# The next image's loads moved from ScalarE's queue to SyncE's, and two transposes of attention scales moved later in TensorE's order

### What is the reference?

```python
qkv = x_flat @ W_qkv.T                                # 12 heads of 64
var_v = jnp.var(v, axis=-1, ddof=1, keepdims=True)
var_k = jnp.var(k, axis=-1, ddof=1, keepdims=True)
scores = var_v @ jnp.swapaxes(var_k, -2, -1) * scale  # N x N, rank 1
out = jax.nn.softmax(scores, axis=-1) @ v
out = out.reshape(B, N, C) @ W_proj.T + b_proj
x = x + conv_ref(_gn(x), W_qkv, W_proj, b_proj)       # layer 0
x = x + displace_ref(_gn(x), offset)                  # layer 1
```

### What does the change do?

The loads of the next image's six tiles are issued by SyncE, all six in a row, right after the broadcast of pair 4's reciprocals, with one wait for the last key and value unit; before, ScalarE issued them at five places from (4, 3) to (5, 5). Pair 5's transpose comes after all of the matmuls of block (4, 1), and pair 0's after the second of six k steps in the second half of unit 4.

```diff
@@ sync
+            def load_x(b, tiles):
+                for t in tiles:
+                    sp.dma_start(x_in[:, t, :], x_t[b, :, t, :]).then_inc(s_xin[t], 16)
...
                     r_broadcast(b, p - 1, later)
+                    if p == NP - 1 and with_next:
+                        sp.wait_ge(s_kv, b * NU + NU)
+                        load_x(b + 1, range(CT))
                     if p < NP - 1:
                         a_write(b, p + 1)
                         a_broadcast(b, p + 1, later)
@@ scalar
-            X_LOADS = {(4, 3): (0, 1), (5, 0): (2,), (5, 1): (3,), (5, 4): (4,), (5, 5): (5,)}
-
-            def load_x(b, tiles):
-                for t in tiles:
-                    act.dma_start(x_in[:, t, :], x_t[b, :, t, :]).then_inc(s_xin[t], 16)
-
...
-                        if with_next and (p, m) in X_LOADS:
-                            load_x(b + 1, X_LOADS[p, m])
@@ tensor
-            def kv_unit(b, u, later, halves=(0, 1)):
+            def kv_unit(b, u, later, halves=(0, 1), amid=None):
...
+                        if amid is not None and half == 1 and k == 1:
+                            a_transpose(b, amid)
...
-                    if j == 0 and amid is not None:
-                        a_transpose(b, amid)
+                if amid is not None:
+                    a_transpose(b, amid)
...
-                        if u == UQ:
-                            a_transpose(b, 0)
-                        kv_unit(b, u, later, (1,))
+                        kv_unit(b, u, later, (1,), 0 if u == UQ else None)
```

### What does the profiler show before the change?

How to read it: one execution, slowest core, us unless ns; L and a number is a source line. 1 busy time by engine, 2 the same in 40 slices (tenths; PEclk the granted TensorE clock), 3 DMA queues, 4 the chain that set the end, 5 groups by cost and what they waited for, 6 DMA issues and landing times.

```text
span 2017.2 us, 33485 instructions
## 1 busy us (share of the span) xinstructions
PE 1963.0 (97%) x12672; PEld 1109.2 (55%) x12672; DVE 1737.4 (86%) x3661; ACT 1205.9 (60%) x1322; POOL 288.3 (14%) x326
## 2 busy tenths in 40 slices
PE   5999989999999999999999999999999999999997
PEld 5755437563565537654375644756356553765443
DVE  7887786999789987999868998699978998599977
ACT  3667634776367772768536783477736777277820
POOL 2100001121012110112001111112101211011121
PEclk8999999999999999999999999999999999999999
DMA  8212312545245561456414562254523555135515
GB/s 332 90 53 61 106 64 84 139 145 171 85 120 155 146 190 44 123 141 194 131 54 137 135 208 89 79 143 143 173 84 116 158 144 140 33 120 144 157 43 188
DMA packets 110193, 255.19 MB, mean 127 GB/s; under 512 B 47312, under 2 KB 48080, under 8 KB 110032
## 3 DMA queue, kind: packets, MB, share of 16 engines
q0 software_dynamic: 31968, 116.41, 20.5%
q1 hardware_dynamic: 72016, 114.62, 18.7%
q10 hardware_dynamic: 6048, 22.02, 3.1%
HBM read 172.93 MB, written 79.73 MB: 125 GB/s over the span
## 4 chain that ended last, share of the span: by engine, by line
PE 61%; DVE 21%; issue 7%; DMA 5%; ACT 4%; SPq 1%; ACTq 0%; DVEq 0%; POOL 0%
PE ps L1418 22%; PE ps L1460 18%; PE ps L1477 17%; DVE bt L952 8%; DVE st L904 4%; ACT ring L726 3%; PE ps L1435 2%; DMA a_sb<-a_rows 2%; DVE bt L1076 1%; DMA a_rows<-at 1%; DVE bt L1073 1%; DVE xv L1089 1%; DVE xv L1086 1%; DMA xv<-in_L_conv_W_qkv 1%; DVE xv L981 1%
## 5 line engine op out<-in xcount | busy, mean ns | idle before, releaser
L726 ACT ACTIVATE ring<-a_sb,coef 128x1024 f32<-128x1024 f32 x768 | 817.7, 1137 | 15.9 <-DMA a_sb<-a_rows 8.8
L1418 PE MATMUL ps<-wkv_hi,h_sp 128*128 128x256 f16 x4608 | 771.8, 273 | 10.7 <-DVE wkv_lo L1272 9.4
L1460 PE MATMUL ps<-ring,xv 128*64 128x512 f32 x3072 | 685.5, 596 | 1.8 <-ACT ring L726 1.6
L1418 PE MATMUL ps<-wkv_lo,h_sp 128*128 128x256 f16 x2304 | 628.9, 273 | 0.0
L952 DVE TENSOR_TENSOR bt<-bt,ring 128x1024 f32<-128x1024 f32 x528 | 615.1, 1213 | 3.2 <-ACT ring L726 1.9
L1418 PEld LDWEIGHTS ps<-wkv_hi,h_sp 128*128 128x128 f16 x4608 | 451.6, 98 | 90.3 <-issue 26.8
L1460 PEld LDWEIGHTS ps<-ring,xv 128*64 128x64 f32 x3072 | 209.8, 137 | 415.2 <-issue 383.6
L710 ACT ACTIVATE xv<-ps 128x256 f32<-128x256 f32 x192 | 72.6, 382 | 519.6 <-DVE st L904 518.7
L1477 PE MATMUL ps<-xv,wp_hi 128*128 128x512 f16 x1152 | 351.4, 381 | 6.4 <-DVE xv L1196 4.7
L904 DVE BATCH_NORM_STATS2 st<-ps 128x6 f32<-128x64 f32 x1536 | 217.3, 212 | 117.1 <-PE ps L1418 116.4
L1418 PEld LDWEIGHTS ps<-wkv_lo,h_sp 128*128 128x128 f16 x2304 | 225.7, 98 | 26.8
(11 more groups left out here) (175 smaller groups left out, 1374.6 us busy)
## 6 DMA issues: line engine op xcount, KB each, us to landing
a_sb<-a_rows SPq DMA_DIRECT2D x96, 512.0 KB, 4.8
out<-xv POOLq DMA_DIRECT2D x84, 512.0 KB, 6.2
xv<-in_x POOLq DMA_DIRECT2D x48, 512.0 KB, 3.6
h_sp<-in_x ACTq DMA_DIRECT2D x42, 512.0 KB, 5.1
shift_rows<-bt POOLq DMA_DIRECT2D x42, 512.0 KB, 3.1
bt<-r_rows SPq DMA_DIRECT2D x80, 256.0 KB, 4.0
bt<-in_x SPq DMA_DIRECT2D x24, 512.0 KB, 9.4
shift_rows<-ring SPq DMA_DIRECT2D x12, 528.0 KB, 15.4
```

What stands on the lines that cost most here:

```text
L726: nc.scalar.activation(ring_of(p, s, m), a_sb[:, h % 4, :], ACT.Exp, scale=coef[:, h, m:m + 1]).then_inc(s_exp, 1)
L1418: last = nc.tensor.matmul(ps[:, kv_bank[u % 2], half * 2 * P:(half + 1) * 2 * P], h_sp[:, k, hp, m * P:(m + 1) * P], wkv[wpart][:, k, q * ...
L1460: last = nc.tensor.matmul(ps[s * HD:(s + 1) * HD, o_bank[p % 2] + j, :], v_sb[:, p, m, s * HD:(s + 1) * HD], ring_of(p, s, m)[:, j * HALF: ...
```

### How long did it take before?

| | before |
|---|---|
| median of 3 runs | 2019.94 us (2019.67 to 2020.2) |
| the profiled execution's own time | 2018.96 us |
| span of its trace | 2017.2 us |
| granted TensorE clock, mean | 0.993 of full speed |
| PE (matmul) busy | 1963.0 us, 97% |
| VectorE (DVE) busy | 1737.4 us, 86% |
| ScalarE (ACT) busy | 1205.9 us, 60% |
| GpSimd (POOL) busy | 288.3 us, 14% |
| SyncE's hardware queue | 114.62 MB, 18.7% of 16 DMA engines |
| ScalarE's hardware queue | 22.02 MB, 3.1% of 16 DMA engines |

### What happened to the run time?

About level: a run takes 0.22% less time than it did.

The changed kernel takes 2014.65 us in the median of 21 runs (2011.55 to 2021.51), against 2019.57 us for the kernel before in as many runs (2017.51 to 2022.52). The ratio is 0.9978, with a 95% interval of 0.9972 to 0.9985: 3.0 to 5.7 us less. The profiled execution took 2016.31 us.

The account below looks back on a forecast made before the run. The prediction took TensorE to bound the kernel. It summed 6.5 us from waits at the two moved transposes and 1 us from the loads to about 2013 us; likeliest 2013.0 us, range 2010.5 to 2016.8.

Parts of the forecast that it names:

- What bounds the kernel: From the first units to the projection TensorE bounds the kernel, almost without gaps; transposes wait 5.5 us for variances, attention 1.6 us for exponentials.
- Pair 0's transpose: Seven waits for variances of about 0.35 us go, each costing some 0.16 us more; coming 0.65 us later covers them.
- Pair 5's transpose: Four waits of 0.4 to 1.1 us go, each costing 0.2 to 0.4 us more; some 1.0 us later, copies hardly move.
- The loads: Without image loads beside pair 5's scales, its exponentials start some 3 us earlier, removing most of 1.6 us of waits; counted 1 us.
- The late burst: Moved loads drain at half pace, delay statistics transfers and the next norm, 3 us in seven images, about 2034 us; slower 0.04.

### Why was the prediction right, and where a step of it was wrong?

The direction and the size were right: 2013.0 us was forecast, 6.9 us under before (its sum of 7.5 us would give 2012.4 us), and 2014.65 us was measured, 4.4 us less by the ratio (0.9978, 0.9972 to 0.9985). Of its three terms one held, one earned nothing that could be measured, and one was too small and was won in part in a way that the prediction did not have. That the total came so near is partly luck: some 3 us too many for pair 5's transpose and 1 to 2 us too few for the loads offset each other in part.

**What bounds the kernel: right.** TensorE's records leave almost no gap in the images, and the seven waits taken away at pair 0's transpose shortened images 1 to 7 (of 0 to 7) by the same 0.51 us each.

**Pair 0's transpose: right, in size too.** The prediction took the listed idle time of 0.35 us and added 0.16 us for the overlap that a wait breaks, because matmuls start before the one ahead has drained. The trace steps down by 0.51 us in each of seven images, 3.59 us in all. With this edit alone the kernel took 2.6 us less (ratio 0.9987, 0.9979 to 0.9996). Records do overlap in this trace: 32 attention matmuls of 0.6 us each fill only 7.09 us. So an idle gap behind a matmul is a lower bound of what the wait costs. The page "Perfetto Trace Analysis" of the Trainium skill says, under "Tensor Engine Instruction (MATMUL, LD_WEIGHTS)", that a matmul's end in the profile is estimated and not observed; no run here shows where the ends really lie.

**Pair 5's transpose: the step that failed.** The prediction counted its four waits in block (4, 1), 0.4 to 1.1 us of idle time and some overlap, as won, some 3 us, and said that the copies behind the transpose would hardly move. The four waits were worth less, 0.07 us each beyond their idle time, by the length of block (4, 1) with and without a wait, and not 0.2 to 0.4, and the transpose comes 0.86 us later, not 1.0, but the waits did go: with the loads and pair 0's transpose moved in both kernels, block (4, 1) is 2.2 us shorter, summed over images 1 to 7, with the later transpose. But VectorE's copies behind it do move wherever the variances were not late. VectorE waits for the transposes before it goes on, 10.8 us over the span before, 12.1 us with pair 0's transpose moved alone, and 16.4 us in the whole change:

```profile
DVE at L927 <- PE ps L1428: 10.8, 18, 1.7
```

```profile
DVE at L926 <- PE ps L1429: 16.4, 19, 1.7
```

Behind the copy VectorE's filter taps and then ScalarE's exponentials of pair 5 come later, 0.5 us in image 6, and TensorE pays in pair 5. A kernel with the loads and pair 0's transpose moved, but pair 5's left where it was, took as little as the whole change (ratio 0.9976, 0.9965 to 0.9987). From block (4, 1), the second block of the fifth pair of heads, to the last attention block it needs 33.24 us in images with early variances and 33.5 to 33.7 us in the others; the whole change needs 33.65 to 33.67 us in five of seven images, whether the variances are early or late. The wait was traded for another one of at least the same size. Without the moved loads the trade is a loss: both transposes moved and the loads left took 242.06 us in this stretch over seven images, against 238.57 us before, so that the kernel was only 1.8 us faster than before (ratio 0.9991, 0.9982 to 1.0).

**The loads: more was won, and only part of it in the way that was forecast.** The prediction had the 8 KB write of pair 5's scales delayed by two image tiles landing beside it, let pair 5's exponentials start some 3 us earlier without them, and gave this 1 us of the 1.6 us of listed waits for exponentials. The delay is there. The landing of that write after its issue, by image 0 to 7 in us, from the traces:

```
before                   5.5  6.1  5.3  6.5  4.7  6.2  5.3  3.3
whole change             3.0  3.2  3.4  3.6  3.5  3.1  2.8  3.1
two loads issued early   5.2  5.3  6.4  5.6  5.3  5.1  6.5  3.1
```

Image 7 loads no next image, and there the write takes 3.1 to 3.3 us in all three: the image loads are the cause of the late landing. The loads moved alone made the kernel 2.2 us faster (ratio 0.9989, 0.9979 to 0.9999); the trace shows 2.74 us less from block (4, 3) to the end of pair 5, as the waits there, too, cost more than their idle time, even where none above 0.1 us is listed: image 6 of before, with none, takes 33.41 us instead of 33.24.

But with the loads moved alone pair 5's exponentials start only 0.0 to 1.4 us earlier, not 3 us (image 5, with late variances, left aside). ScalarE was seldom waiting for the scales there: before, it stood idle at the first of these exponentials in images 0 and 3 alone, for 0.26 and 0.64 us. What the prediction put at nothing is ScalarE's own time for issuing the loads, in front of the exponentials of block (4, 4). The fourth image (image 3) before, then with the loads moved alone:

```profile
936.96 0.38 ACT L710 ACTIVATE xv<-ps 128x256 f32<-128x256 f32 x1 [0.77 <-DVE st L904]
936.97 0.82 ACTq L703 DMA_DIRECT2D h_sp<-in_x  x2
937.89 4.27 ACT L726 ACTIVATE ring<-a_sb,coef 128x1024 f32<-128x1024 f32 x4 [0.55 <-issue]
```

```profile
936.05 0.38 ACT L711 ACTIVATE xv<-ps 128x256 f32<-128x256 f32 x1 [0.77 <-DVE st L903]
936.33 4.33 ACT L727 ACTIVATE ring<-a_sb,coef 128x1024 f32<-128x1024 f32 x4
```

In images 0 to 6 of before these exponentials start 0.10 us after the second load is issued; the 0.55 us of idle time listed as issue lie almost wholly within the issuing. With the loads moved alone they start 0.2 to 0.7 us earlier, measured from block (4, 1), in the images other than 5. From there ScalarE runs to pair 5 with almost no gap, so the lead stays: in images 1, 2 and 6 it makes 0.59, 0.23 and 0.24 us of the 0.59, 0.28 and 0.24 us by which pair 5's exponentials start earlier, in images 0 and 3 it makes 0.27 of 0.63 us and 0.68 of 1.40 us, and in image 4 the 0.58 us were lost again, as ScalarE then waited for the scales. So in the order before, at least half of what ScalarE gained is its own issuing time, and the rest is the earlier scales. This division is read from two traces; no run separates the two.

With pair 5's transpose later as well, the scales come later and their delay counts for more: with both transposes moved and the loads left, ScalarE stood 0.3 to 0.7 us for them in four images. With two of the six loads issued by SyncE just ahead of the write, it stood there in each of images 0 to 6, and the kernel was 4.4 us slower than before and 8.9 us slower than the whole change. The queue is not without effect either: with the same two transposes and all six loads on ScalarE's queue the kernel was 1.8 us faster than before. The write landed about as late in both kernels (5.1 to 6.5 and 4.6 to 6.3 us), but behind the loads in SyncE's order it was issued 0.4 to 1.3 us later in images 1 to 6. The page "DMA: Bandwidth & Descriptors" of the Trainium skill says, under "Queues, rings and completion order", that SyncE and ScalarE each own a row of rings on the same 16 DMA engines, and that each engine goes round the rows with work. The trace agrees that the two queues share the engines, since the write took 4.6 to 6.5 us behind loads on the other row and 5.1 to 6.5 us behind loads on its own; in what order the engines serve the rows no run here shows.

**The late burst: harmless, as forecast.** The way to a slower kernel, a burst that drains too slowly and holds up the next image's norm, did not come about. In the fourth image the six loads were issued from 962.70 us and had landed by 975.0 us, 3 MB in 12 us; the small transfer behind them came at 978.54 us, and ScalarE first read the tiles at 984 us. From the last block of pair 5 to the unit of the next image in which pair 0's transpose stands, both traces take 61.22 us from image 1 on.

**The main cause of the 4.4 us** is then two things of about equal weight: 3.6 us by the trace (2.6 us by the timed runs) from pair 0's transpose, which no longer waits 0.35 us seven times, and 2 to 3 us from the image loads, which ScalarE no longer issues in front of its exponentials and which no longer delay pair 5's scales. A kernel with these two alone, pair 5's transpose left in its place, took 4.7 us less than before. What stays open is why VectorE's variances come late in single images of single executions, up to 3.0 us after the start of block (4, 1) instead of 0.6 to 1.4 us, and why pair 5's scales landed late in image 4 of both traces of the whole change. Part of that is seen: SyncE issued their write 0.8 us after VectorE's copy instead of at once, as an 8 KB write of reciprocals ahead of it took 2.6 us to land instead of 1.4, and ScalarE then stood 1.2 us for the second half of the broadcast.

### What carries over to other kernels?

A wait on the bounding engine can be moved, but the engine behind it waits for the same instruction: before a wait is counted as won, look at who waits for what stands behind it, and whether that has slack until the next use. In the fourth image TensorE first uses pair 0's and pair 5's scales about as long after their transposes, 13.3 and 13.9 us. Behind pair 0's, VectorE is busy for 6.0 and ScalarE for 4.9 of the next 13.4 us, and the whole wait was won; behind pair 5's they are busy for 13.2 and 13.6 of the next 13.6 us, and the wait came back some 20 us later under another name. A small transfer on the path and a bulk load did not share the DMA engines well here, and the load's issuing took time on an engine that had none to spare. Move the bulk load to where its data are early enough, no small transfer is under way and its issuer is free; changing its queue alone was not enough.

### What was not expected of the hardware?

The 8 KB write of pair 5's scales to DRAM landed 2.8 to 3.8 us after its issue with no image loads under way, and in 4.6 to 6.5 us with 1 MB of loads landing, nearly the same whether those stood on the other hardware queue or ahead of it on its own. Issuing two loads took ScalarE 0.82 us and delayed its next exponentials by 0.2 to 0.7 us. Two loads of 512 KB, 25 us too early, cost 8.9 us over seven images. And a wait whose idle time isn't listed at all, because matmul records overlap, still cost up to 0.3 us an image.
